# A recurrent layer, attention and a mixture of experts on one core: the third stage's first statistics moved into the second stage, and side work of attention spread over more steps

**Profile.** How to read it: one execution, slowest core, us unless ns; L and a number is a source line. 1 busy time by engine, 2 the same in 40 slices (tenths; PEclk the granted TensorE clock), 3 DMA queues, 4 the chain that set the end, 5 groups by cost and what they waited for, 6 DMA issues and landing times.

```text
span 1038.8 us, 25396 instructions
## 1 busy us (share of the span) xinstructions
PE 789.8 (76%) x8366; PEld 482.8 (46%) x8367; DVE 804.5 (77%) x1600; ACT 583.4 (56%) x1198; POOL 531.3 (51%) x669
## 2 busy tenths in 40 slices
PE   3677746699998989898878888857989999994000
PEld 2454534323444444343433444336877888884000
DVE  7798779787885697989887888338899888888512
ACT  6746248736774677787746777734554555551000
POOL 9600089701216272625116587835888156665775
PEclk9999889957996798999967999967999999998555
DMA  7820015401110111211101212003444445543432
GB/s 190 303 111 1 1 42 168 162 27 42 53 52 27 40 55 49 63 33 33 32 17 50 68 56 63 27 26 80 130 121 130 105 121 130 130 123 105 120 83 71
DMA packets 132074, 84.19 MB, mean 81 GB/s; under 512 B 54521, under 2 KB 117629, under 8 KB 131983
## 3 DMA queue, kind: packets, MB, share of 16 engines
q1 hardware_dynamic: 123790, 66.20, 22.1%
q0 software_dynamic: 8192, 16.79, 6.0%
HBM read 30.25 MB, written 41.94 MB: 70 GB/s over the span
## 4 chain that ended last, share of the span: by engine, by line
PE 58%; DVE 10%; POOL 10%; issue 8%; ACT 8%; DMA 1%; ACTq 0%; POOLq 0%; DVEq 0%
PE bank L1338 55%; ACT arena L854 5%; POOL HT L756 3%; POOL Z L756 3%; DVE arena L1037 2%; DVE arena L1101 2%; POOL xh L500 2%; PE bank L1342 2%; POOL rr L496 1%; PE bank L1518 1%; DVE QK L1294 1%; DVE Z L1021 1%; ACT arena L764 1%; DVE mom L956 1%; DVE Z L1028 1%
## 5 line engine op out<-in xcount | busy, mean ns | idle before, releaser
L1101 DVE TENSOR_REDUCE arena<-bank 128x2 f32<-128x512 f32 x512 | 330.0, 685 | 76.6 <-PE bank L1338 74.4
L854 ACT ACTIVATE arena<-bank 128x512 f32<-128x512 f32 x512 | 286.0, 594 | 139.0 <-PE bank L1338 137.8
L1338 PE MATMUL bank<-QK 32*128 32x256 f16 (+1 forms) x2048 | 184.0, 297 | 51.7 <-ACT arena L854 30.8
L1338 PE MATMUL bank<-w2p,QK 128*128 x1280 | 216.8, 246 | 1.4 <-DVE arena L1301 1.4
L929 ACT ACTIVATE arena<-bank,b1s 128x256 f32<-128x256 f32 x320 | 125.5, 476 | 107.8 <-PE bank L1338 103.2
L1338 PE MATMUL bank<-arena,w1h 128*128 128x256 f16 x640 | 166.4, 277 | 5.5 <-DVE arena L1301 2.3
L688 POOL DMA_INDIRECT expert_in<-HT,idx x128 | 134.3, 1049 | 63.9 <-issue 28.3
L1338 PE MATMUL bank<-arena,VA 128*32 128x256 f32 x2048 | 152.8, 421 | 0.7 <-ACT arena L854 0.7
L1338 PEld LDWEIGHTS bank<-QK 32*128 32x128 f16 (+1 forms) x2048 | 52.0, 94 | 187.2 <-ACT arena L854 146.7
L1338 PEld LDWEIGHTS bank<-w2p,QK 128*128 128x128 f16 x1280 | 124.1, 98 | 10.6 <-issue 1.7
L1296 DVE TENSOR_TENSOR QK<-arena,QK 128x1024 f16<-128x1024 f32 x80 | 98.0, 1225 | 2.7
(11 more groups left out here) (158 smaller groups left out, 1145.0 us busy)
## 6 DMA issues: line engine op xcount, KB each, us to landing
QK<-qk_parts SPq DMA_DIRECT2D x96, 128.0 KB, 2.6
expert_in<-arena SPq DMA_DIRECT2D x40, 256.0 KB, 3.3
expert_out<-arena SPq DMA_DIRECT2D x80, 128.0 KB
qk_parts<-arena SPq DMA_DIRECT2D x16, 512.0 KB, 2.9
X<-x SPq DMA_DIRECT2D x8, 512.0 KB, 5.9
wst<-w SPq DMA_DIRECT2D x16, 256.0 KB, 2.7
out<-arena SPq DMA_DIRECT2D x16, 256.0 KB, 2.6
expert_in<-HT,idx POOLq DMA_INDIRECT x128
```

What stands on the lines that cost most here:

```text
L854: nc.scalar.activation(PT[t % 8], bank[3 + t % 2][:, :], ACT.Exp, scale=DH ** -0.5)\
L1101: V.tensor_reduce(nmax[n % 2][:, :, 4 * j + g], bank[u % 3][:, :].rearrange("p (q t) -> p q t", q=2), AX.X, ALU.max, negate=True).then_inc ...
L1338: return nc.tensor.matmul(dst, lhsT, rhs, start=start, stop=stop)
```

**Timings so far.**

- time, median of 3 runs: 1039.34 us (1030.83 to 1040.2)
- time of the profiled execution: 1040.6 us
- its span: 1038.8 us
- busy, share of the span: TensorE 76%, VectorE 77%, ScalarE 56%, GpSimd 51%
- second stage: about 50 to 131 us
- third stage: about 131 to 206 us
- attention: about 206 to 688 us
- experts: about 705 to 947 us
- TensorE's granted clock, mean: 0.877
- the same from 206.0 to 219.5 us: 0.52

**Task.**

```python
# x: 32 sequences x 256 tokens x 128
x = x + recurrent(layernorm(x))          # gates, a scan along each sequence, a projection back to 128
u = layernorm(x)                         # the input of the block that follows
h = layernorm(u) * g1 + be1
q, k, v = h @ Wq, h @ Wk, h @ Wv         # 16 heads of 8
z = u + softmax(q @ k.T / sqrt(8)) @ v @ Wo
m = layernorm(z) * g2 + be2
w, idx = top_k(softmax(m @ Wg), 2)       # 2 of 8 experts for each token
w = w / sum(w)
moe = sum(w * (gelu(m @ W1[idx] + b1[idx]) @ W2[idx] + b2[idx]))
out = x + (z + moe)
```

**Modification.** Octets 0 and 1 of the third stage: the statistics of octet 0 run on VectorE after unit 18 of the scans, its offsets after unit 20, and the statistics of octet 1 after the last scan, ahead of the last addition of y. GpSimd does power 0, both normalisings of octet 0 and power 1 as their inputs come; all that writes Z (the scans' working place) now waits for the last scan. The banks of y are swapped by octet, so that the first transposes of the third stage do not need the last y's banks. In attention, routing takes one part of its work at a step where it took two, its counts move from block 21 to 22, the four bias-shift products go in pairs at steps 0 and 1 (all were at step 3), the logits in pairs at steps 3 and 4, the maxima's transpose goes from step 7 to 8, and the scatter starts at block 24 where it started at block 22, so that part of it falls behind the loop.

```diff
@@ gpsimd
-            for j in range(NO):
-                normed3(2 * j)
-                normed3(2 * j + 1)
+            normed3(0)
+            normed3(1)
+            power3(1)
+            pool.wait_ge(scan_done, 2 * NCH * NO)
+            zed(0)
+            zed(1)
+            for j in range(1, NO):
+                for i in (2 * j, 2 * j + 1):
+                    normed3(i)
+                    zed(i)
                 if j + 1 < NO:
                     power3(j + 1)
...
             def scatter_step(i):
-                first = 16 * (ROUTE0 + 2) + 4
-                return first + i * (16 * NB - 4 - first) // (2 * HN)
+                return 16 * (ROUTE0 + 4) + i * 12 // 5
...
+            for _ in range(5):
+                scatter_due(32 * NB)
             pool.wait_ge(norm_last, 1)
             nc.gpsimd.tensor_tensor(rr[1][:, 0, :], vv[1][:, 0, :], mhalf[:, 0, :], ALU.pow).then_inc(rs_last, 1)
+            for _ in range(4):
+                scatter_due(32 * NB)
             lo5(LAST)
+            while scatter_due(32 * NB):
+                pass
@@ scalar
+            act.wait_ge(scan_done, 2 * NCH * NO)
             for i in range(NG + 1):
                 if i < NG:
                     zed(i)
...
-                    if c == 2 and b == ROUTE0 + 1:
+                    if c == 2 and b == ROUTE0 + 2:
                         exp_gate(0)
...
-                    if b + 1 < NB and c == 8:
+                    if b + 1 < NB and c == 9:
                         max_evac(b + 1)
@@ vector
-                    V.tensor_tensor(x, bank[4 + 2 * (j % 2) + h][:, :].rearrange("p (n d) -> p n d", d=D),
+                    V.tensor_tensor(x, bank[6 - 2 * (j % 2) + h][:, :].rearrange("p (n d) -> p n d", d=D),
...
                 if u % NCH == 2 and u > NCH:
                     add_y(u // NCH - 1)
+                if u == NCH * NO - 6:
+                    moments3(0)
+                if u == NCH * NO - 4:
+                    offsets(0, rs3, nmr3, 2)
+            moments3(1)
             add_y(NO - 1)
...
-            moments3(0)
             for j in range(NO):
                 if j >= 2:
                     dve.wait_ge(z_pool, 2 * j - 2)
-                offsets(j, rs3, nmr3, 2)
                 if j >= 1:
+                    offsets(j, rs3, nmr3, 2)
                     lo3(2 * j - 1)
-                if j + 1 < NO:
+                if 1 <= j < NO - 1:
                     moments3(j + 1)
...
-                    if c == 4 and 2 <= b < 2 + NE:
+                    if c == 5 and 2 <= b < 2 + NE:
+                        if group_at(b - 7) is not None:
+                            dve.wait_ge(lg_done, group_at(b - 7) + 1)
                         b1_add(b - 2)
-                    if c == 5 and group_at(b - 7) is not None:
+                    if c == 6 and group_at(b - 7) is not None:
                         read_logits(group_at(b - 7))
-                    if b == ROUTE0 and 6 <= c < 14 or b == ROUTE0 + 1 and c >= 6:
+                    if 16 * ROUTE0 + 6 <= 16 * b + c < 16 * ROUTE0 + 22 or 16 * ROUTE0 + 37 <= 16 * b + c < 16 * NB:
                         next(first_route, None)
-                        next(first_route, None)
-                    if b == ROUTE0 + 1 and c == 5:
-                        next(first_route)
@@ tensor
             pe.wait_ge(w3_ready, 2)
-            pe.wait_ge(x1_ready, NG)
+            pe.wait_ge(x1_ready, NG - 2)
+            pe.wait_ge(scan_done, 2 * NCH * NO)
             for i in range(NG + 1):
                 if i < NG:
                     tp3_step(i)
+                if i == 2:
+                    pe.wait_ge(x1_ready, NG)
                 if i >= 1:
                     qkv(i - 1)
...
-                if c == 3 and 2 <= b < 2 + NE:
-                    b1_shift(b - 2)
-                if c == 3 and group_at(b - 7) is not None:
+                if c < 2 and 2 <= b < 2 + NE:
+                    b1_shift(b - 2, c)
+                if c in (3, 4) and group_at(b - 7) is not None:
                     pe.wait_ge(x3_ready, b - 1)
                     pe.wait_ge(lg_read, group_at(b - 7))
-                    logits(group_at(b - 7), bank[7][:, 288:288 + 4 * NE], MT)
-                if c == 3 and b == ROUTE0 + 1:
+                    logits(group_at(b - 7), bank[7][:, 288:288 + 4 * NE], MT, range(2 * c - 6, 2 * c - 4))
+                if c == 3 and b == ROUTE0 + 2:
                     pe.wait_ge(x3_ready, b - 1)
                     counts(0, bank[7][:, 320:320 + 2 * NE])
...
-                if b + 1 < NB and c == 7:
+                if b + 1 < NB and c == 8:
...
                     max_t(b + 1)
```

More of the change, by code:

```diff
@@ L576, in power3 @@
                     pool.wait_ge(z_act, 2 * j - 2)
+                    pool.wait_ge(z_pool, 2 * j - 2)
                 power(j, norm3, rs3, 2)
@@ L587, in normed3, with zed @@
                 last.then_inc(xh3, 1)
-                k = 4 * (i % 2) + 3
+            def zed(i):
+                j, k = i // 2, 4 * (i % 2) + 3
                 scaled(Z[:, 4 * i + 3, :], X[:, 4 * i + 3, :], j, 0, k).then_inc(z_pool, 1)
             power3(0)
-            for j in range(NO):
-                normed3(2 * j)
-                normed3(2 * j + 1)
+            normed3(0)
[8 more added lines that the diff above has]
+                    zed(i)
                 if j + 1 < NO:
@@ L702, in scatter_due @@
                         pool.wait_ge(idx_ready, 1)
-                    pool.wait_ge(st_done, scatter_step(i) + 1)
+                    pool.wait_ge(st_done, min(scatter_step(i), 16 * NB - 1) + 1)
                     scatter(i // 2, i % 2)
@@ L1043, in add_y, with moments3 @@
                     x = tiles(X, 2 * j + h)
-                    V.tensor_tensor(x, bank[4 + 2 * (j % 2) + h][:, :].rearrange("p (n d) -> p n d", d=D),
+                    V.tensor_tensor(x, bank[6 - 2 * (j % 2) + h][:, :].rearrange("p (n d) -> p n d", d=D),
                                     x, ALU.add).then_inc(x1_ready, 1)
+            def moments3(j):
+                dve.wait_ge(x1_ready, 2 * j + 2)
+                stats(j, X)
+                moments(j, norm3, True)
             values(0)
@@ L1392, in y_step @@
                             r = slice(HK * h, HK * h + HK)
-                            dst = bank[4 + 2 * (j % 2) + h][:, d]
+                            dst = bank[6 - 2 * (j % 2) + h][:, d]
                             if c < 0:
@@ L1502, in max_t, with b1_shift @@
                 last.then_inc(nmt_done, 1)
[L1504 to L1507, removed]
+            def b1_shift(k, half):
+                if half == 0:
+                    pe.wait_ge(wst_in[k % 2], 16 * (k // 2 + 1))
+                    pe.wait_ge(x3_ready, k + 1)
+                for c in range(FC // 2 * half, FC // 2 * half + FC // 2):
                     last = mm(bank[7][:, 256 + FC * k + c:256 + FC * k + c + 1], wst[k % 2][:, P * c:P * c + P],
                               aff[:, 3:4])
-                last.then_inc(b1_done, 1)
+                if half == 1:
+                    last.then_inc(b1_done, 1)
             def ctx_t(b):
@@ L1539, in tp5_group, with logits @@
                 transposes(bank[6], xh[j % 2], 4 * g).then_inc(tp5, 1)
-            def logits(k, dst, mt):
-                pe.wait_ge(mt_ready, k + 1)
-                for t in range(4):
+            def logits(k, dst, mt, tiles=range(4)):
+                if tiles[0] == 0:
+                    pe.wait_ge(mt_ready, k + 1)
+                for t in tiles:
                     last = mm(dst[:, NE * t:NE * t + NE], mt[:, P * t:P * t + P], wgs[:, :])
-                last.then_inc(lg_done, 1)
+                if tiles[-1] == 3:
+                    last.then_inc(lg_done, 1)
             def counts(part, dst):
@@ L1583, in _ @@
                         pe.wait_ge(lg_read, group_at(b - 7) + 1)
-                    if b == ROUTE0 + 1:
+                    if b == ROUTE0 + 2:
                         pe.wait_ge(cnt_read, 1)
```

**Predicted.** Two places were to count: the third stage's fill, after which GpSimd sets the pace, and the first half's routing, with VectorE overfilled. 1039.3 - 8.5 - 5 - 1 + 1 gave about 1026 us, 8 in 10 between 1013 and 1037.

**Outcome.** The edit saved 2.2% of the run time.

| | before | after |
|---|---|---|
| median | 1032.63 us (10 runs, 1026.96 to 1042.97) | 1008.84 us (10 runs, 1004.75 to 1017.14) |
| ratio after to before | | 0.9779, 95% interval 0.9737 to 0.982 |
| profiled execution, its span | 1040.6, 1038.8 us | 1015.48, 1013.7 us |
| TensorE's granted clock, mean | 0.877 | 0.894 |

The kernel became faster by 2.2% (1.8 to 2.6), about 23 us. That is more than the 13 us forecast, and the median lies under the range's low end of 1013 us. Both profiled executions lie above their medians, by 8 and 7 us, so what the profiles show block by block holds for these executions, and the sizes of the parts are taken from the timed runs.

A forecast was written before the change was run, and what follows sets the result against it.

The forecast's parts named there:

- The direction: Whole kernel: faster by over 1% given 0.64, within 1% 0.31, slower 0.05.
- the first mechanism: Second stage's end: octet 0 and power 1 ready when y ends, so third-stage transposes follow at once; about 8.5 us.
- bias shifts and logits: Attention's side work: moving the bias shifts and logits wins 1 us, stated without working.
- The starting point: Time of the kernel before, from which the forecast's terms are subtracted: 1039.3 us.
- The third stage's fill: Between second and third stage: octet 1's normalising comes near 136 us instead of 144.43, about 8.5 us won.
- Routing: First half's routing in attention: about 10.7 us lost in two stretches, of which 5 us come back.
- The scatter behind the loop: After attention's loop: the later scatter may cost 1 us.
- The prediction's rival: Attention: clock drops two more stretches, 6.3 us each; scatter delays last power 5 us; about 1048 us; slower given 0.05.

**Why the prediction was wrong.**

The direction and the first mechanism were right; the gain was put at 13 us where about 23 were measured. The step that failed most is the term for bias shifts and logits, at 1 us. Beside the two kernels, six with a part of the change each were timed and profiled. Block times below are from profiled executions, counted from VectorE's addition of attention's result at step 13 of one block to that of the next.

- **The starting point, 1039.3 us.** It was the median of three executions; ten give 1032.63. Of the 17 us between the forecast 1026 and the measured 1008.84, 6.7 come from there and about 10 from the gain itself: 23.8 us between the medians, where 13.3 were forecast.
- **The third stage's fill, forecast at 8.5 us.** Right, and a little small. Octet 1's normalising was forecast near 136 us and came at 134.35, where it was at 144.43. The last y of the second stage ends at 131.5 us; 132.4 was forecast, because the statistics amid the scans were taken to cost their full 2.84 us there. With the statistics, power and normalising of the first two octets moved alone the kernel took 1025.04 us, 0.9895 of before (0.9846 to 0.9945), 10.9 us less (5.7 to 16).
- **Bias shifts and logits, forecast at 1 us.** This is the step that failed. With the bias shifts, logits and the maxima's transpose alone changed, the kernel took 1021.66 us, 0.9886 of before (0.9839 to 0.9933), 11.8 us less. The prediction gave no working for its 1 us; that is about the length of the products that move (1.05 us), and what waits for them is not in it. The shift's end releases GpSimd's scaling of the expert weight, and behind it in program order stand the moments, the power and the rows of the second layernorm, for which TensorE waited 2.57 us, until 319.69. The clock fell within that wait and stood at 0.52 over a block of 25.65 us. With the bias shifts alone moved from step 3 to steps 0 and 1 the wait is 0.19 us, the clock 1.00, and the block 13.81 us. All four profiled kernels with the shifts at step 3 have a wait of 2.56 to 2.75 us and a block of 23.1 to 25.7; the four with the shifts moved have 0.19 or 0.34 us and 13.8 to 18.1.
- **The maxima's transpose was not priced at all.** One step later, it alone shortened the 1.2 GHz stretch at attention's start from 42 to 24 us. All four profiled kernels with the move show 24 us, all four without it 40 or 42. By the end of block 1 that is worth 5.7 us (251.45 to 245.75), and nearly every ordinary block is shorter by another 0.16 to 0.18 us (12.52 to 12.36, 13.18 to 13.00). That kernel took 1025.18 us, 0.9888 of before (0.9833 to 0.9942). The clock of 0.52 from 206.0 to 219.5 us stood in the table of before, and the prediction did not ask what would end it.
- **Routing, forecast at 5 us.** Its own blocks gained as forecast, 5.8 us: 69.13 to 63.29 us in the four of them when it ran alone. But that kernel took 1034.34 us, a ratio of 1.0001 (0.9958 to 1.0045).
- **The scatter behind the loop, forecast at 1 us.** With routing and scatter alone changed, the last power starts 8.64 us after the last addition where it took 3.24, since GpSimd issues scatters at 1.26 us each ahead of it. So the scatter costs 5.4 us, which is why the routing's gain is gone. The prediction's rival had named this delay, at 5 us, and the sum had it at 1. In the whole change's profile the power comes 3.24 us after the addition: there block 32 took 13.28 us where it took 8.85, and the scatters ahead of the power were issued meanwhile.
- **The rival.** That a thinner routing would drop the clock for two more stretches came true in part: with the change block 23 takes 17.54 us for 13.25, but blocks 20 to 22 together take 8.2 us less.

The main cause of the measured outcome is thus two shares of nearly equal size that add: the fill of the third stage hidden in the second (1.05%), and side work of attention placed so that TensorE neither waits for GpSimd nor runs as long at 1.2 GHz (1.14%). The routing with its later scatter adds nothing that can be told from zero (0.0%, 0.4 either way).

Three things stay open. The bias shifts alone (0.9813, 0.9704 to 0.9922) and the maxima's move alone (0.9888) add to more than both together with the logits (0.9886), so their shares of the 11.8 us are not settled. The traces point at the logits in pairs as a cost, though they never ran by themselves: a block with logits takes 13.00 us with the maxima's move alone, and 13.25 or 13.26 in the three kernels that also have the pairs.

Blocks 31 and 32 together take 9.2 us more in the profile of the change, at clocks of 0.68 and 0.50 where they were 1.00 and 0.95. Block 31 is long (17.4 to 17.7 us) in the three kernels with the logits in pairs, and in no other (12.98 with the maxima's move alone, 14.34 with the bias shifts alone). In all three the clock falls while the second pair runs; with the bias shifts alone it falls 0.5 us after the logits, and for a few us only. Why it falls there was not found.

Last, each kernel has one trace. The kernel before took anything from 1025.49 us at a mean clock of 0.898 to 1045.83 at 0.871 with nothing changed, so how often each low stretch comes in other executions is not known; the parts' sizes rest on the timed runs.

**What to carry to other kernels.**

- Price moved side work by what its semaphore releases, not by its own length: follow the engine that it frees in program order until someone on the path waits. Here 1 us of products, two to three steps earlier, took 2.4 us off a wait, and with it went a block at half clock.
- Read the granted clock block by block before summing anything. Here the block with a wait of 2.57 us at its start took 11.8 us longer than with one of 0.19.
- Work that is put behind a loop "where there is room" needs its count and its price there: here scatters at 1.26 us each stood ahead of one power that everything waited for, the last four of them issued when its input was ready, and they cost 5.4 us.
- Take the starting time from more than three executions. Here three gave 1039.34 us and ten 1032.63, and the difference is half of the gain that was forecast.

**What the runs showed of the hardware.**

In attention the granted clock decided more than the waits did. The wait at the turn of blocks 6 and 7 was 2.57 us, and block 7, with 1.8 us of it inside, took 11.8 us longer than where the wait was 0.19 us and the clock stayed full. This is not strictly tied to the wait's length: in the change the wait was 0.34 us, at 297.04, and yet the clock fell at 304 us for some 10 us.

In the kernel before TensorE stayed at 1.2 GHz for 42 us from attention's start, busy 21.77 of the first 24 us and 15.79 of the next 18. In a kernel that differs only in where one transpose and its copy stand, it was busy 22.06 of the first 24 us and then ran at 2.4 GHz. The Trainium skill, "TensorE: Matmul & The Clock Gate", Part 1, says that the throttled state is the default and that activity releases the throttle. The trace agrees in part: both kernels were active from the start, and only one had its full clock after 24 us. So a small move of work inside a nearly full stretch was worth 5.7 us in these traces.

GpSimd took 0.78 us for each 128x128 tile of the second layernorm amid attention (6.23 us for 8), and VectorE 0.28 us for such a tile at attention's end in the change (1.14 us for 4). The Trainium skill, "GPSIMD Engine Reference", section 4.1, names VectorE for elementwise work on a tile, and these rows agree. For operations with one input the same row of its table puts GpSimd at roughly line rate; here, with one tile and two values per partition as inputs, it took 2.8 times as long as VectorE. Amid attention VectorE was busy 11.17 of 12.80 us in an ordinary stretch, and what helped was to let GpSimd's chain start earlier; no run tried these rows on VectorE.
